# A graph layer and routed experts on one core: column order of the second graph layer, early transposes of x, and halved steps between the graph layers and the experts

### What does this kernel compute?

```python
def gat_conv(x, src, dst, W, a_src, a_dst, b, heads, out_ch):
    h = (x @ W).reshape(n, heads, out_ch)
    e = leaky_relu((h * a_src).sum(-1)[src] + (h * a_dst).sum(-1)[dst], 0.2)
    alpha = softmax of e over the edges that end in one node
    return segment_sum(h[src] * alpha[:, :, None], dst).reshape(n, heads * out_ch) + b

def gnn(x):                                   # self-loops are added to the edges
    h = elu(gat_conv(x, src, dst, W1, a_src1, a_dst1, b1, 8, 768))
    return gat_conv(h, src, dst, W2, a_src2, a_dst2, b2, 1, 768)

def ffn(x):
    probs = softmax(x @ Wg + bg)
    comb = one_hot(argmax(probs), 8) * max(probs)
    y = gelu(x @ W1[e] + b1[e]) @ W2[e] + b2[e]      # for each expert e
    out = sum over e of y * comb
    v = clip(out @ Wv + bv, -3, 3)
    mask = sigmoid(x @ Wm + bm) is among the 12 largest
    gr, gi = diagonal of (tridiagonal(v) - i)^-1
    return out + bk_scale * (clip([gr, gi] * mask, -10, 10) @ Wo + bo)

x = x + gnn(layernorm(x))
x = x + ffn(layernorm(x))
```

### What does the change do?

- The rows of gw2 are laid on partitions as those of gw1 are (row k*128+p), and the aggregations, the biases and head_down follow that order, so that they read contiguous columns where they read every third.
- At the start x is transposed before its mean is taken off; the mean is spread by a matmul and subtracted while the transposes are copied out of PSUM. The first half of gw1 is loaded in three pieces, each with a semaphore of its own.
- The last head's head_down finishes the first 384 columns before the others. The dot products of the second layer are made by halves and read PSUM.
- The second layer's output is added to x by halves, and x is transposed with its mean in it; the gate's weights have their column means taken off instead. The sum of squares is made by ScalarE, and VectorE's xn takes mean and root in one operation.
- WARM's counts are changed.

```diff
-WARM = (6, 4, 9, 13, 2, 9, 4, 6, 4, 4, 8, 20)
+WARM = (3, 5, 3, 4, 2, 2, 2, 6, 4, 4, 8, 20)
...
                     rows_ = gw1[half * 3 * P:(half + 1) * 3 * P, unit * D:(unit + 1) * D]
-                    return rows_.rearrange("(k p) c -> p k c", p=P)
-                at = (unit - HEADS) * D + half * 3 * P
-                return gw2[at:at + 3 * P, :].rearrange("(p k) c -> p k c", p=P)
+                else:
+                    at = (unit - HEADS) * D + half * 3 * P
+                    rows_ = gw2[at:at + 3 * P, :]
+                return rows_.rearrange("(k p) c -> p k c", p=P)
 
             sp.dma_start(x_sb[:, :], x).then_inc(x_in, 16)
             for n in range(GNN_HALVES):
                 if n >= RING:
                     sp.wait_ge(used, n - RING + 1)
-                sp.dma_start(slots[n % RING][:, :, :], gnn_half(n)).then_inc(gnn_in[n % RING], 16)
+                if n == 0:
+                    for k in range(3):
+                        sp.dma_start(slots[0][:, k, :], gnn_half(0)[:, k, :]).then_inc(first_in[k], 16)
+                else:
+                    sp.dma_start(slots[n % RING][:, :, :], gnn_half(n)).then_inc(gnn_in[n % RING], 16)
...
             act.wait_ge(used, GNN_HALVES)
+            act.wait_ge(dots2_done, 2)
             S.copy(blocks(h2_sb[:, :]), ps[:, 0:2, 0:HB]).then_inc(h2_ready, 1)
             act.wait_ge(att_shift, 3)
             S.activation(att_p[:, 0, :], att_e[:, 0, :], ACT.Exp, bias=col(MX)).then_inc(att_exp, 1)
-            act.wait_ge(xT_done, 4)
-            S.copy(xT[:, 3:KT, :].rearrange("p k t -> p (k t)"), ps[:, 6, 0:HB]).then_inc(xT_second, 1)
+            act.wait_ge(xT_done, 3)
+            S.copy(xT[:, 0:3, :].rearrange("p k t -> p (k t)"), ps[:, 5, 0:HB]).then_inc(xT_first, 1)
+            act.wait_ge(mean2_ready, 1)
+            S.activation(xc[:, :], x1[:, :], ACT.Square, bias=col(MEAN), accum_out=col(SS)).then_inc(squares, 1)
...
+            def take_mean(i):
+                V.tensor_scalar(col(MEAN), col(SUM), 1.0 / D, None, ALU.mult).then_inc(mean_ready, 1)
+                dve.wait_ge(mean_ready, i)
+
             def normalise(source, i):
 
-                step(V.tensor_scalar(col(MEAN), col(SUM), 1.0 / D, None, ALU.mult))
                 V.tensor_scalar(xc[:, :], source[:, :], col(MEAN), None, ALU.subtract).then_inc(xc_ready, 1)
                 dve.wait_ge(xc_ready, i)
                 step(V.tensor_tensor_reduce(out=xn[:, :], in0=xc[:, :], in1=xc[:, :], scale=1.0, scalar=0.0,
                                             op0=ALU.mult, op1=ALU.add, accum_out=col(SS)))
                 V.tensor_scalar(col(VAR), col(SS), 1.0 / D, EPS, ALU.mult, ALU.add).then_inc(var_ready, 1)
 
-            def take_xT(i):
-
-                dve.wait_ge(xT_done, 2 * i - 1)
-                V.tensor_copy(xT[:, 0:3, :].rearrange("p k t -> p (k t)"), ps[:, 5, 0:HB]).then_inc(xT_first, 1)
-                if i == 1:
-                    dve.wait_ge(xT_done, 2)
-                    V.tensor_copy(xT[:, 3:KT, :].rearrange("p k t -> p (k t)"), ps[:, 6, 0:HB]).then_inc(xT_first, 1)
+            def take_xT():
+
+                dve.wait_ge(mean_spread, 1)
+                step(V.tensor_copy(mean_row[:, :], ps[:, 4, 0:P]))
+                for half in range(2):
+                    dve.wait_ge(xT_done, half + 1)
+                    V.tensor_tensor(xT[:, 3 * half:3 * half + 3, :],
+                                    ps[:, 5 + half, 0:HB].rearrange("p (k t) -> p k t", k=3),
+                                    mean_row[:, :].unsqueeze(1).to_broadcast([P, 3, P]),
+                                    ALU.subtract).then_inc(xT_first, 1)
 
             dve.wait_ge(x_in, 16)
             step(V.reduce_sum(col(SUM), x_sb[:, :], AX))
+            take_mean(1)
+            take_xT()
             normalise(x_sb, 1)
-            take_xT(1)
...
+            def centre_gate():
+                dve.wait_ge(gate_sums, 1)
+                step(V.tensor_scalar(gate_mean[:, :], ps[:, 6, 0:EXPERTS + 1], 1.0 / D, None, ALU.mult))
+                V.tensor_tensor(gate_w[:, :, :], gate_w[:, :, :],
+                                gate_mean[:, :].unsqueeze(1).to_broadcast([P, KT, EXPERTS + 1]),
+                                ALU.subtract).then_inc(gate_centred, 1)
...
-            dve.wait_ge(h2_ready, 1)
+            def dot2(j, b):
+                return V.tensor_tensor_reduce(out=xn[:, b * HB:(b + 1) * HB], in0=ps[:, b, 0:HB],
+                                              in1=att2_rows[:, j, b * HB:(b + 1) * HB], scale=1.0, scalar=0.0,
+                                              op0=ALU.mult, op1=ALU.add, accum_out=alpha2[:, j, b:b + 1])
+
             dve.wait_ge(spread, HEADS + 1)
-            for j in range(2):
-                dot = V.tensor_tensor_reduce(out=xc[:, :], in0=h2_sb[:, :],
-                                             in1=att2_rows[:, j, :], scale=1.0, scalar=0.0,
-                                             op0=ALU.mult, op1=ALU.add, accum_out=alpha2[:, j, :])
-                if j == 0:
-                    dot.then_inc(alpha_used, 1)
-                    dve.wait_ge(alpha_used, HEADS + 1)
-            dot.then_inc(alpha_used, 1)
-            dve.wait_ge(alpha_used, HEADS + 2)
+            dve.wait_ge(h2_half, 1)
+            step(dot2(0, 0))
+            dot2(1, 0).then_inc(dots2_half, 1)
+            dve.wait_ge(dots2_half, 1)
+            dve.wait_ge(used, GNN_HALVES)
+            dot2(0, 1).then_inc(alpha_used, 1)
+            dve.wait_ge(alpha_used, HEADS + 1)
+            dot2(1, 1).then_inc(dots2_done, 2)
+            dve.wait_ge(dots2_done, 2)
 
             e, p = att_e[:, 0, :], att_p[:, 0, :]
             dve.wait_ge(att_scores, 3)
-            step(V.tensor_scalar(p, ps[:, 4, 0:P], alpha2[:, 1, :], None, ALU.add))
+            step(V.tensor_scalar(p, ps[:, 4, 0:P], alpha2[:, 1, 0:1], alpha2[:, 1, 1:2], ALU.add, ALU.add))
...
             V.tensor_copy(att_T[:, 0, :], ps[:, 4, P:2 * P]).then_inc(att_ready, 1)
-            dve.wait_ge(out2_done, 1)
+            centre_gate()
             dve.wait_ge(att_ready, 3)
-            step(V.scalar_tensor_tensor(out=blocks(x1[:, :]), in0=ps[:, 2:4, 0:HB], scalar=col(RS),
-                                        in1=blocks(x1[:, :]), op0=ALU.mult, op1=ALU.add, accum_out=col(SUM)))
-            normalise(x1, 2)
-            take_xT(2)
+            for b in range(2):
+                dve.wait_ge(out2_done, b + 1)
+                V.scalar_tensor_tensor(out=x1[:, b * HB:(b + 1) * HB], in0=ps[:, 2 + b, 0:HB], scalar=col(RS),
+                                       in1=x1[:, b * HB:(b + 1) * HB], op0=ALU.mult, op1=ALU.add,
+                                       accum_out=sums2[:, b:b + 1]).then_inc(x1_half, 1)
+            dve.wait_ge(x1_half, 2)
+            step(V.tensor_scalar(col(SUM), sums2[:, 0:1], sums2[:, 1:2], None, ALU.add))
+            V.tensor_scalar(col(MEAN), col(SUM), -1.0 / D, None, ALU.mult).then_inc(mean2_ready, 1)
+            dve.wait_ge(xT_done, 4)
+            V.tensor_copy(xT[:, 3:KT, :].rearrange("p k t -> p (k t)"), ps[:, 6, 0:HB]).then_inc(xT_second, 1)
+            dve.wait_ge(mean2_ready, 1)
+            dve.wait_ge(squares, 1)
+            V.tensor_scalar(col(VAR), col(SS), 1.0 / D, EPS, ALU.mult, ALU.add).then_inc(var_ready, 1)
             dve.wait_ge(rstd_ready, 2)
-            V.tensor_scalar(xn[:, :], xc[:, :], col(RSTD), None, ALU.mult).then_inc(xn_ready, 1)
+            V.tensor_scalar(xn[:, :], x1[:, :], col(MEAN), col(RSTD), ALU.add, ALU.mult).then_inc(xn_ready, 1)
...
-            def turn_x(i):
-                pe.wait_ge(xc_ready, i)
-                for half in range(2):
-                    for k in range(3):
-                        c = (3 * half + k) * P
-                        last = T.transpose(ps[:, 5 + half, k * P:(k + 1) * P], xc[:, c:c + P], ident[:, :])
-                    last.then_inc(xT_done, 1)
+            def turn_x_half(source, half):
+                for k in range(3):
+                    c = (3 * half + k) * P
+                    last = T.transpose(ps[:, 5 + half, k * P:(k + 1) * P], source[:, c:c + P], ident[:, :])
+                last.then_inc(xT_done, 1)
 
             def stay_warm(n, bank=7):
...
 
             pe.wait_ge(consts, 1)
             stay_warm(WARM[0])
-            turn_x(1)
+            pe.wait_ge(x_in, 16)
+            turn_x_half(x_sb, 0)
+            turn_x_half(x_sb, 1)
+            stay_warm(1)
+            pe.wait_ge(mean_ready, 1)
+            T.matmul(ps[:, 4, 0:P], col(MEAN).to_broadcast([P, P]), ident[:, :], start=True,
+                     stop=True).then_inc(mean_spread, 1)
             stay_warm(WARM[1])
...
+                        if n == 0:
+                            pe.wait_ge(first_in[k], 16)
...
-                    first = HB * (k % 2)
-                    last = T.matmul(ps[:, 5 + k % 2, j * P:(j + 1) * P], h_sb[:, h, first + j:first + HB:3],
+                    c = HB * (k % 2) + j * P
```

(64 more changed lines are left out.)

### What did one profiled run look like?

How to read it: one execution, slowest core, us unless ns; L and a number is a source line. 1 busy time by engine, 2 the same in 40 slices (tenths; PEclk the granted TensorE clock), 3 DMA queues, 4 the chain that set the end, 5 groups by cost and what they waited for, 6 DMA issues and landing times.

```text
span 518.8 us, 6207 instructions
## 1 busy us (share of the span) xinstructions
PE 478.5 (92%) x2374; PEld 244.8 (47%) x2374; DVE 136.3 (26%) x354; ACT 60.7 (12%) x111; POOL 35.8 (7%) x53
## 2 busy tenths in 40 slices
PE   7999999999999999999999999797889879788981
PEld 5666676677559544344344353243233225224351
DVE  7464686436106511010010010010010001001156
ACT  0210211001001122020020020020020002002000
POOL 3432250000000210100000000000000000000000
PEclk9999999999999999999999999999999999999996
DMA  8999976865999499999999999999999999999800
GB/s 277 374 379 402 420 311 222 290 238 207 403 425 425 182 387 422 424 427 422 422 428 424 425 423 425 426 422 425 427 422 427 425 425 424 424 429 422 353 1 30
DMA packets 28444, 190.22 MB, mean 367 GB/s; under 512 B 5423, under 2 KB 5631, under 8 KB 12045
## 3 DMA queue, kind: packets, MB, share of 16 engines
q1 hardware_dynamic: 25132, 189.56, 89.5%
q10 hardware_dynamic: 2720, 0.41, 0.5%
q0 software_dynamic: 576, 0.06, 0.1%
HBM read 189.62 MB, written 0.39 MB: 366 GB/s over the span
## 4 chain that ended last, share of the span: by engine, by line
PE 62%; DMA 21%; SPq 12%; DVE 3%; issue 1%; DVEq 0%
PE ps L1154 14%; DMA chunk<-in_L_ffn_W 13%; PE ps L1127 12%; PE ps L952 12%; PE ps L992 12%; SPq L323 7%; DMA lower<-in_L_ffn_W 6%; SPq L318 4%; PE ps L980 3%; PE ps L932 2%; PE ps L1140 2%; DMA slot<-in_L_gnn_W 1%; PE ps L1101 1%; PE ps L1197 0%; PE ps L962 0%
## 5 line engine op out<-in xcount | busy, mean ns | idle before, releaser
L1127 PE MATMUL ps<-chunk,gathered 128*64 128x512 f32 x576 | 131.6, 598 | 18.2 <-DMA chunk<-in_L_ffn_W 17.9
L1154 PE MATMUL ps<-lower,hidden 128*64 128x384 f32 x768 | 131.8, 491 | 7.1 <-DMA lower<-in_L_ffn_W 7.1
L1154 PEld LDWEIGHTS ps<-lower,hidden 128*64 128x64 f32 x768 | 52.6, 137 | 72.6 <-issue 58.2
L1127 PEld LDWEIGHTS ps<-chunk,gathered 128*64 128x64 f32 x576 | 38.3, 137 | 99.9 <-issue 64.6
L952 PE MATMUL ps<-slot,xT 128*128 128x384 f32 x192 | 64.1, 488 | 0.3 <-DMA slot<-in_L_gnn_W 0.3
L992 PE MATMUL ps<-slot,eluT 128*128 128x384 f32 x192 | 63.1, 486 | 0.0
L787 DVE TENSOR_TENSOR biased<-ps,b_T 128x384 f32<-128x384 f32 x32 | 17.1, 555 | 136.4 <-PE ps L1140 136.4
L992 PEld LDWEIGHTS ps<-slot,eluT 128*128 128x128 f32 x192 | 36.1, 190 | 23.8
L952 PEld LDWEIGHTS ps<-slot,xT 128*128 128x128 f32 x192 | 35.7, 190 | 23.0 <-issue 0.5
L795 DVE TENSOR_SCALAR place_top<-slot_no,rank,small 128x128 f32<-128x128 f32 x8 | 2.8, 350 | 139.1 <-PE ps L1174 139.1
L932 PE MATMUL ps<-ident 128*128 128x128 f32 x178 | 24.2, 292 | 2.9 <-DVE ident L535 2.9
(11 more groups left out here) (259 smaller groups left out, 221.4 us busy)
## 6 DMA issues: line engine op xcount, KB each, us to landing
chunk<-in_L_ffn_W SPq DMA_DIRECT2D x48, 1536.0 KB, 29.3
lower<-in_L_ffn_W SPq DMA_DIRECT2D x64, 1152.0 KB, 30.9
slot<-in_L_gnn_W SPq DMA_DIRECT2D x32, 1152.0 KB, 12.8
x_sb<-in_x SPq DMA_DIRECT2D x1, 384.0 KB, 3.2
out<-xc SPq DMA_DIRECT2D x1, 384.0 KB, 2.3
wv_half<-in_L_ffn_Wv ACTq DMA_DIRECT2D x2, 96.0 KB
b_rows<-in_L_ffn_b ACTq DMA_DIRECT2D x1, 96.0 KB
rows<-in_L_gnn_a_src POOLq DMA_DIRECT2D x3, 3.0 KB, 4.9
```

The lines of the kernel that those rows point to most:

```text
L1127: last = T.matmul(ps[b * CAP:(b + 1) * CAP, s, 0:BANK], gathered[:, k, :], chunks[k][:, at:at + BANK], start=(k == 0), stop=(k == KT - 1))
L1154: last = T.matmul(ps[c * CAP:(c + 1) * CAP, 4, 0:HB], hidden[:, q, k, b, :], lowers[i][:, k, c * HB:(c + 1) * HB], start=(i == 0 and k == ...
```

### How long did it take before?

| what | value |
|---|---|
| time, median of 3 runs | 520.47 us (520.01 to 521.61) |
| profiled execution | 520.65 us, its span 518.8 us |
| PE busy | 478.5 us, 92% of the span |
| DVE busy | 136.3 us, 26% |
| ACT busy | 60.7 us, 12% |
| DMA moved | 190.22 MB, mean 367 GB/s |
| queue q1 (the weights) | 89.5% of 16 engines' span |
| chain that ended last | PE 62%, DMA 21%, SPq 12%, DVE 3% |

### What happened to the run time?

New time over old: 0.9879, so faster.

The changed kernel takes 514.27 us (median of 4 runs, 513.88 to 514.61), beside 520.89 us (520.01 to 521.61) for the kernel before in the same comparison: a ratio of 0.9879 with a 95% interval of 0.9860 to 0.9898. That is 6.6 us less; 513.5 us was predicted. The profiled execution took 513.88 us.

A forecast was written before the change was run, and what follows sets the result against it. The experts' weight stream bounds the end, and TensorE's gapless path sets its restart. Terms 0.8 + 2.8 + 1.7 + 1.5 + 0.2 = 7.0 us off 520.5 give 513.5 us, range 510.0 to 516.5.

The forecast's parts named there:

- The end moves one for one with the first reload: Experts' weight stream: whatever brings forward its restart, once the first expert's first chunk is used, brings the end forward equally.
- The stream stands still from 173.5 to 176.5 us: Experts' weight stream: it stands still over that span, then runs at 414 GB/s for nearly the whole remaining span.
- The 3.2 us that the forecast counted for the steps: Steps behind the last head: 1.7 us from layer two's dot products and 1.5 us from the routing chain.
- Up to the experts TensorE is busy without a gap: Path up to the stream's restart: TensorE has no gap there, so each microsecond saved counts.
- Strided weight reads cost 0.69 us a pair of aggregations: Graph layers' aggregations: contiguous columns save about 0.69 us in each of eight pairs, 5.5 us in all.
- VectorE withholds most of that for heads 0 to 3: Aggregations of heads 0 to 3: VectorE is nearly the limit, so only 0.8 us counted; heads 4 to 7 give 2.8.
- Dot products by halves save 1.7 us: Layer two's dot products: they start on a finished half of the columns, ending near 156.6 instead of 158.29 us.
- the norm and gate 1.5 us: Routing chain: no subtraction, overlapped halves, ScalarE's square and the root as longest part; an estimated 1.5 us saved.
- the forecast of 156.6 us: Layer two: the dot product that ended at 158.29 us should end near 156.6 us.
- A slower outcome if the second layer's weights arrive late and the square loads a table: Second layer's weights and routing chain: both together could cost more than 7.0 us and give 523 us; slower 0.03.
- The start saves 0.2 us: Kernel start: early transposes and three loads start TensorE earlier, but its next half of weights limits this to 0.2 us.

### Why was the prediction right?

**The main cause.** The time fell because the first reload of an expert's buffer, the first load that waits until a buffer has been used, comes 5.84 us sooner (176.51 to 170.67 us), and from there to the end the kernel is bound by the stream of the experts' weights at about 415 GB/s. Two parts made it, about even: the graph layers' aggregations read contiguous columns, and the steps from the last head to the gate are shorter. With the strided row order alone put back the kernel took 517.78 us, and with those steps alone put back 517.95 us, against 514.27 us with both.

**The end moves one for one with the first reload: held, within what can be resolved.** In six profiled executions, of both kernels and four variants, the time from the first reload to the experts' last matmuls was 316.1 to 317.6 us, though the reload itself lay anywhere from 168.6 to 176.5 us. That spread of 1.6 us also covers the 0.8 us by which the time (6.6 us less) outran the reload (5.8 us less); no run assigns it to a cause.

**The stream stands still from 173.5 to 176.5 us: too short.** It stood still for 5.7 us, from about 170.8 us on. This matters, because two kinds of saving act on it. The shorter steps behind the last head only shorten the standstill: with them put back it was 5.6 us instead of 2.8, and the loads ahead of it ended at the same time. The row order brings those loads forward: with it put back the standstill stayed at 2.8 us. The 3.2 us that the forecast counted for the steps would not have fitted into 3 us of standstill.

**Up to the experts TensorE is busy without a gap, and so it is the bound: true for the heads, not behind them.** From 155.5 to 173.6 us 11.8 of TensorE's 18.1 us were dummy matmuls. What set the pace there was the row of steps on VectorE, ScalarE and GpSimd that TensorE waited for, and that row is what the change shortened: both dot products were done 2.9 us after the last head's matmuls before, and 1.4 us after them now.

**Strided weight reads cost 0.69 us a pair of aggregations: held.** A weight load of 128 columns took 262 ns with a stride of three float32 and 192 ns without; twelve records went from 2.03 to 1.34 us. For heads 4 to 7 the saving was 2.8 us, as predicted. The Trainium skill's page SBUF — State Buffer, in the section Door 1: The DMA port swizzle, says that an access that crosses to a new 16-byte line pays a penalty, and that two hits in a line are needed for full bandwidth. By that figure a step of 12 bytes, with a new line at three of four columns, would be the slower one; 262 against 192 ns agree in direction, but no run here tried another stride.

**VectorE withholds most of that for heads 0 to 3: roughly held, with a cause that was not seen.** 0.8 us was counted, 0.5 us came, of 2.8. What held it back was less VectorE's own work than two GpSimd broadcasts beside it: an operation of 0.35 us took 1.95 us while one ran, and in the kernel before it had taken 1.94 us. With the broadcasts that are not yet needed put off until these aggregations were done, the stretch took 17.32 instead of 19.49 us, and the first reload came 2.03 us sooner; the kernel took 512.78 us, a gain that is not clear of the noise. In the six profiled executions, each of the 15 operations of this kind (tensor_scalar, 128x384) that began while a broadcast ran ended 0.20 to 0.23 us after that broadcast, wherever in it they had begun; the two that began with a broadcast or 0.03 us ahead of it took 0.36 us, as without one. The Trainium skill's page SBUF — State Buffer, section Who interferes with whom, says that VectorE's two-port operations and GpSimd exclude each other for a whole instruction; a 1.95 us operation beside a 2.00 us broadcast agrees. No row names the mode in which an operation ran.

**Dot products by halves save 1.7 us, the norm and gate 1.5 us: right, a little high.** They saved 1.4 and 1.3 us. The dot products read PSUM at 0.56 us a half, and their second pair ended 1.4 us after the last head's matmuls, where the forecast of 156.6 us left 1.1. In the norm the longest part is, as forecast, ScalarE's square and the root after it. The chain after shows the square (start, duration, what), then GpSimd's root and VectorE's scaling:

```profile
159.76 0.94 ACT xc L482 x2
161.04 0.61 POOL small L397
161.67 0.68 DVE xn L755
```

The gate's matmuls had ended near 161.4 us, before the scaling that the logits wait for.

**A slower outcome if the second layer's weights arrive late and the square loads a table: did not occur.** TensorE was idle for 0.0 us before the matmuls on those weights, and no table load came with the square.

**The start saves 0.2 us: wrong in sign, 0.2 us were lost.** TensorE starts on weights 1.6 us sooner (7.46 instead of 9.06 us), but then waits 1.64 us for the second half of gw1's first head. Three loads in place of one pushed the issue of that half from 3.28 to 4.23 us, and it is the half on which the rest of the path depends. With one load again the first reload came 0.33 us sooner.

**The sum.** 7.0 us was the sum of the terms, taken off 520.5 us; the reload moved 5.84 us. The forecast was too high by 0.3 us for heads 0 to 3, 0.3 for the dot products, 0.2 for the norm and 0.4 at the start. That the time still fell by 6.6 us, close to the 7.0, owes something to the unassigned 0.8 us, and that is luck. The kernel before took 520.89 us beside it, so the 514.27 us stand 0.8 us above the forecast.

### What carries over to other kernels?

Where a stream sets the end, look for the last moment at which it stands still, and price every change by what it does to the restart. There are then two kinds of saving: one that only shortens the standstill is worth at most the standstill (2.8 us are left here; no run went below that), one that also brings forward the loads ahead of it is not bounded so. A busy engine that runs dummies is not the one to shorten; look at what the dummies cover. Look at the stationary operand's step as well as the moving one's, and when an engine runs an operation at several times its usual duration, look at what its neighbour runs in those microseconds.

### What was not expected of the hardware?

A load of 1152 KB issued 0.95 us later (4.23 instead of 3.28 us) landed only about 0.4 us later: the wait for it ended at 12.77 us before and at 13.23 us after. The bytes ahead of it in the queue were the same. And in the profiled executions with three pieces that matmul began at 13.23 (twice), 13.37 and 14.40 us with the same issue order, so the landing of an early load can vary by a microsecond, more than the change at the start was worth.
